# A recommender tower on one core: layers between the last products, prologue steps in another order, and strips of a regrouping written in a chain

## The chip, the cores and the metric

The kernel runs on one core of one Trainium2 chip. The metric is the device time of one execution in microseconds (us); lower is better. The time before is the median of three runs.

## The reference

For each of 2048 samples, 26 embedding rows of 128 numbers are looked up and joined with the sample's dense vector to 27 features. All products of two different features (351 of them) and the dense vector go through three layers.

```python
e = jnp.stack([tbl_0[ids[:, 0]], ..., tbl_25[ids[:, 25]]], axis=1)
all_emb = jnp.concatenate([bottom_output[:, None, :], e], axis=1)
gram = jnp.einsum('bfd,bgd->bfg', all_emb, all_emb)
z = gram[:, _TRIU_I, _TRIU_J]
h = jnp.concatenate([z, r_bottom_output], axis=1)
h = jnp.maximum(h @ W_top1 + b_top1, 0.0)     # 479 -> 512
h = jnp.maximum(h @ W_top2 + b_top2, 0.0)     # 512 -> 256
y = h @ W_top3                                # 256 -> 1
```

All data are float32.

## The kernel before

The batch is cut into NT = 16 tiles of P = 128 samples. The first seven chunks of the layers have two tiles each (chunk c has tiles 2c and 2c + 1); chunk 7 is tile 14 and chunk 8 (LAST) is tile 15.

**Features.** Ten small tables (HOT) lie in SBUF as a high and a low part. GpSimd gathers the rows of the other 16 tables (and of four of the ten for tiles 0, 1, 14 and 15) from HBM, four tables to a group, through a ring of ten slots (L375); a *turn* (t, g) transposes one such group on TensorE (L649), and ScalarE copies it to embT (L524). A *pick* p looks rows of one table in SBUF up for up to four tiles: VectorE makes one-hot columns in two or three parts (L446, three slots), TensorE multiplies them with the high and low part (L633, L634), ScalarE copies the result to hotT (L515). Turns and picks share three PSUM banks (featP). stage(t) on ScalarE brings the tile's dense vectors from botT (stage_bottom, L544) and its picked features from hotT (stage_picked, L533) into embT.

**Products.** gram(t, u) is a unit of 64 products of 27 x 27 (L666; 128 weight loads and 128 matmuls in the trace), for one half of a tile, in one of three PSUM banks (workP). It is copied to the tile gram (L381), by ScalarE for u = 0 and by VectorE for u = 1.

**Regrouping.** When all units of a chunk are copied, SyncE's queue writes the four strips of gram to HBM (write_products, L287) and reads pairs back as columns, zT (read_pairs, L296, three DMAs). The reads wait for all four writes (gram_out, L292) and for the last use of zT by the chunk ahead. The writes and reads of chunk 8 are shared by SyncE and ScalarE. The next chunk's copies into gram wait until all strips have landed.

**Layers.** hidden1(c, y) is half of the first layer (L683 for the dense part from botT, L687 for zT), hidden2(c) the second (L702), y(c) the third (L715). h1T and h2T hold one chunk each.

**Order.** All engines go through one list, STEPS, and each does its part of every step in that order: nothing overtakes on an engine. A window(t) has the turns of tile t, the picks that start at tile t + 1 and the layers that are due; last_windows() writes out the steps of tiles 14 and 15. SyncE does regroup(c) at the step gram(last tile of c, 1), the store at y, and at hidden1(c, 1) it waits for that step and loads the dense vectors of chunk c + 2 into the half of botT that is now free (load_bottom, L305 and L349 to L351; chunk 7's load brings those of chunk 8 too). stage(14) stands right behind gram(13, 1) and waits for the load of chunk 7 (L541).

The last steps before, from window 13 on (tile 13's turns and picks shortened):

```
turn 13.0, pick, turn 13.1, hidden1(5,1), turn 13.2, turn 13.3, picks, gram(13,0), pick, gram(13,1),
turn 14.0, 14.1, hidden2(5), turn 14.2, 14.3, 14.4, gram(14,0), y(5), gram(14,1),
turn 15.0, 15.1, 15.2, hidden1(6,0), turn 15.3, 15.4, hidden1(6,1), gram(15,0), gram(15,1),
hidden2(6), hidden1(7,0), y(6), hidden1(7,1), hidden2(7), y(7), hidden1(8,0), hidden1(8,1), hidden2(8), y(8)
```

## Time and profile before

| | before |
|---|---|
| median of 3 runs | 383.88 us (383.86 to 386.45) |
| profiled execution | 382.42 us |
| its span in the profile | 380.3 us |
| granted TensorE clock, mean | 0.987 |
| TensorE busy | 349.2 us (92%) |
| VectorE busy | 225.0 us (59%) |
| GpSimd busy | 260.5 us (68%) |
| ScalarE busy | 129.4 us (34%) |
| DMA | 36.69 MB, mean 96 GB/s |

The span is what the profile sees of the execution; some 2 us lie around it. A busy share near 90% for one engine says that its idle times are what is left to gain. In rows of the trace, a bracket at the end of a row is the idle time of that engine ahead of the row and what ended it; "issue" means that nothing the profile shows was waited for. PEclk is the granted clock as a share of full speed, 0.5 being 1.2 GHz.

### The profile page before, as it was taken

How to read it: one execution, taken by the hardware profiler on the slowest of the kernel's cores; microseconds unless marked ns; L12 is line 12 of the kernel's file. 1: busy time of each engine (PE TensorE's matmuls, PEld its weight loads, DVE VectorE, ACT ScalarE, POOL GpSimd, SP SyncE). 2: the span in 40 equal slices, each digit the busy share in tenths (PEclk: the TensorE clock that was granted, in tenths of full speed). 3: DMA queues.
4: the chain of work that ended last, by engine and by line, in shares of the span. 5: the costliest groups of instructions: out<-in, count | busy, mean ns of one | idle time of the engine just before them, and what ended most of it. 6: DMA issues, size and time to landing. Idle time of an engine off the chain costs nothing.

```text
span 380.3 us, 12734 instructions
## 1 busy us (share of the span) xinstructions
PE 349.2 (92%) x5788; PEld 298.8 (79%) x5788; DVE 225.0 (59%) x181; ACT 129.4 (34%) x233; POOL 260.5 (68%) x280
## 2 busy tenths in 40 slices
PE   0997999999999999999999999999999999949885
PEld 0876888787888788888788878888888889849775
DVE  5899999995663855598364826667163635101121
ACT  2566424252423242052423324133334242324000
POOL 6777777777777777777777777777777777772000
PEclk9999999999999999999999999999999999977999
DMA  7993521763223522263222722226223622453130
GB/s 186 252 247 88 134 54 49 223 137 94 50 72 84 146 59 65 54 127 104 57 71 52 154 77 70 57 64 153 69 68 72 157 60 69 91 142 63 30 57 1
DMA packets 44742, 36.69 MB, mean 96 GB/s; under 512 B 33465, under 2 KB 38531, under 8 KB 44689
## 3 DMA queue, kind: packets, MB, share of 16 engines
q1 hardware_dynamic: 34310, 17.79, 20.2%
q0 software_dynamic: 8704, 17.84, 17.8%
q8 instruction: 45, 0.74, 0.8%
q10 hardware_dynamic: 1675, 0.26, 0.4%
q14 instruction: 8, 0.07, 0.1%
HBM read 29.67 MB, written 6.20 MB: 94 GB/s over the span
## 4 chain that ended last, share of the span: by engine, by line
PE 79%; DMA 7%; issue 5%; POOL 5%; SPq 2%; DVE 1%; ACT 0%; DVEq 0%
PE featP L633 17%; PE featP L634 16%; PE workP L666 14%; PE workP L687 11%; PE workP L702 8%; PE featP L649 7%; POOL rows L375 5%; PE workP L683 4%; DMA scratch<-gram 3%; DMA zT<-scratch 2%; PE idsP L606 2%; DMA rows<-table,idx_all 1%; SPq L287 1%; SPq L296 1%; PE workP L715 1%
## 5 line engine op out<-in xcount | busy, mean ns | idle before, releaser
L375 POOL DMA_INDIRECT rows<-table,idx_all x272 | 259.6, 954 | 83.6 <-issue 81.4
L446 DVE TENSOR_TENSOR onehot<-idsP,rowid 125x1536 fp32r<-125x1536 f32 (+4 forms) x112 | 185.7, 1712 | 30.1 <-PE featP L634 29.0
L633 PE MATMUL featP<-onehot,hot_hi 125*128 125x512 f32 (+2 forms) x400 | 144.4, 369 | 6.7 <-DVE hot_lo L461 6.0
L634 PE MATMUL featP<-onehot,hot_lo 125*128 125x512 f32 (+2 forms) x400 | 140.0, 358 | 0.0
L633 PEld LDWEIGHTS featP<-onehot,hot_hi 125*128 125x128 f32 x400 | 78.1, 195 | 16.8 <-DVE hot_lo L461 6.3
L634 PEld LDWEIGHTS featP<-onehot,hot_lo 125*128 125x128 f32 x400 | 78.2, 196 | 7.5
L666 PEld LDWEIGHTS workP<-embT 128*32 128x32 f32 x4096 | 47.4, 111 | 28.7 <-issue 26.1
L666 PE MATMUL workP<-embT 128*32 128x27 f32 x4096 | 57.9, 197 | 12.7 <-issue 7.6
L515 ACT COPY hotT<-featP 128x512 f32<-128x512 f32 (+3 forms) x49 | 22.7, 474 | 93.8 <-PE featP L634 93.7
L381 DVE COPY gram<-workP 128x432 f32<-128x432 f32 x16 | 9.7, 607 | 66.8 <-PE workP L666 63.6
L687 PE MATMUL workP<-zT,weights 126*128 126x256 f32 (+1 forms) x216 | 48.2, 359 | 0.8 <-DMA zT<-scratch 0.8
L524 ACT COPY embT<-featP 128x512 f32<-128x512 f32 x68 | 37.9, 589 | 28.5 <-PE featP L649 28.2
L408 DVE TENSOR_SCALAR hidden<-workP,b_sb 128x256 f32<-128x256 f32 (+1 forms) x38 | 15.6, 452 | 50.4 <-PE workP L687 29.2
L687 PEld LDWEIGHTS workP<-zT,weights 126*128 126x128 f32 x216 | 38.0, 192 | 6.5 <-DMA zT<-scratch 1.9
L649 PE MATMUL featP<-ident,rows 128*128 128x128 f32 x272 | 39.6, 282 | 2.0 <-DMA rows<-table,idx_all 1.4
L649 PEld LDWEIGHTS featP<-ident,rows 128*128 128x128 f32 x272 | 32.2, 145 | 5.8 <-ACT embT L524 1.6
L533 ACT COPY embT<-hotT 128x512 f32<-128x512 f32 (+1 forms) x44 | 35.5, 868 | 0.0
L702 PE MATMUL workP<-hidden,weights 128*128 128x256 f32 (+1 forms) x144 | 29.7, 360 | 1.7 <-DVE hidden L408 1.6
L702 PEld LDWEIGHTS workP<-hidden,weights 128*128 128x128 f32 x144 | 24.6, 190 | 5.5 <-ACT ysb L381 1.0
L381 ACT COPY gram<-workP 128x432 f32<-128x432 f32 x16 | 8.3, 520 | 42.3 <-PE workP L666 42.3
L683 PE MATMUL workP<-botT,weights 128*128 128x256 f32 (+1 forms) x72 | 21.1, 375 | 0.0
L606 PE MATMUL idsP<-hot_idf,identR 128*128 128x512 f32 (+4 forms) x44 | 16.5, 379 | 3.3 <-DVE hot_idf L434 3.3
(33 smaller groups left out, 78.1 us busy)
## 6 DMA issues: line engine op xcount, KB each, us to landing
scratch<-gram SPq DMA_DIRECT2D x28, 189.0 KB
rows<-table,idx_all POOLq DMA_INDIRECT x272
zT<-scratch SPq DMA_DIRECT2D x21, 126.0 KB
weights<-table SPq DMA_DIRECT2D x3, 560.0 KB
embT<-table SPq DMA_DIRECT2D x2, 560.0 KB
botT<-bottom SPq DMA_DIRECT2D x8, 128.0 KB, 2.4
weights<-w SPq DMA_DIRECT2D x1, 1024.0 KB
scratch<-gram SPq DMA_DIRECT2D x6, 94.5 KB
```

The costliest lines, as they stand in the source:

```text
L375: nc.gpsimd.indirect_dma_start(rows[:, slot, m, :], None, tables[(COLD + HOT)[GROUP * g + m]], bass.IndirectOffsetOnAxis(ap=idx_all[:, k, ...
L446: nc.vector.tensor_tensor(onehot[:, j % 3, 0:hi - lo, 0:cols], idsP[0:HP, p % 2, 0:cols].unsqueeze(1).to_broadcast([HP, hi - lo, cols]), r ...
L524: nc.scalar.copy(embT[:, :, GROUP * g:GROUP * g + w], featP[:, feat_at(step), 0:w * P].rearrange("p (f b) -> p b f", f=w)).then_inc(feat_f ...
L533: return nc.scalar.copy(embT[:, :, NCOLD + a:NCOLD + b], hotT[:, a:b, at:at + P].rearrange("p f b -> p b f"))
L606: nc.tensor.matmul(idsP[:, p % 2, 0:cols], identR[0:rows_of, at:at + 1].to_broadcast([rows_of, P]), hot_idf[0:rows_of, 0:cols], start=True ...
L633: nc.tensor.matmul(acc, hot_hi[n][:, c, :], columns, start=c == 0, stop=False)
L634: last = nc.tensor.matmul(acc, hot_lo[n][:, c, :], columns, start=False, stop=c == CUT[n] - 1)
L649: last = nc.tensor.transpose(featP[:, feat_at(step), m * P:(m + 1) * P], rows[:, k % ROWS_RING, m, :], ident[:])
L666: last = nc.tensor.matmul(workP[32 * q:32 * q + 32, work_at(step), m * NF:(m + 1) * NF], embT[:, b, :], embT[:, b, 0:NF], start=True, stop ...
L683: nc.tensor.matmul(acc, w1_sb[:, 3, col], botT[:, half, cols], start=True, stop=False)
L687: last = nc.tensor.matmul(acc, w1_sb[0:K, kt, col], zT[0:K, kt, cols], start=False, stop=kt == 2)
L702: last = nc.tensor.matmul(acc, w2_sb[:, k, o * P:(o + 1) * P], h1T[:, k, 0:n], start=k == 0, stop=k == H1 // P - 1)
```

## The change

- **The end.** hidden1(5, 1) leaves window 13 and comes behind turn(14, 1). hidden2(5) follows turn(14, 4). Turns and layers stand between the two product units of tile 14 and of tile 15. In the last chunks hidden1(8, 0) comes ahead of hidden2(7), and hidden1(8, 1) ahead of y(7). For this the hidden layer of chunk 8 has the other half of h1T's columns (hidden_columns).
- **The prologue.** pick 5, the last of the first window, goes ahead of turn(0, 4); ScalarE stages most picked features of tile 0 before it and one table's after it, and two of its later table conversions (make_hi) come a step earlier.
- **The regrouping.** For chunks 0 to 7, each strip's write after the first waits until the one ahead has landed.
- **One more wait.** ScalarE's copy of turn(15, 0) waits for gram(14, 1), which now comes later than that turn.

The last steps after:

```
turn 13.0, pick, turn 13.1, pick, turn 13.2, 13.3, pick, gram(13,0), pick, gram(13,1),
turn 14.0, 14.1, hidden1(5,1), turn 14.2, 14.3, 14.4, hidden2(5), gram(14,0),
turn 15.0, 15.1, 15.2, gram(14,1), hidden1(6,0), turn 15.3, 15.4, y(5), gram(15,0), hidden1(6,1), gram(15,1),
hidden2(6), hidden1(7,0), y(6), hidden1(7,1), hidden1(8,0), hidden2(7), hidden1(8,1), y(7), hidden2(8), y(8)
```

```diff
--- before.py
+++ after.py
@@ -99,6 +99,12 @@
 
     at = P if c == LAST else 0
     return (c - 1 if c == LAST else c) % 2, slice(at, at + P * len(CHUNKS[c]))
+
+
+def hidden_columns(c):
+
+    at = P if c == LAST else 0
+    return slice(at, at + P * len(CHUNKS[c]))
 
 
 def columns_of(c):
@@ -210,6 +216,8 @@
 
             picks = [x for x in picks_from(t + 1) if t != 1 or x not in picks_from(2)[:2]]
             tower = tower_steps(t)
+            if t == NT - 3:
+                tower.remove(("hidden1", LAST - 3, 1))
             late = [x for x in tower if x[0] == "y"]
             tower = [x for x in tower if x[0] != "y"]
             steps = []
@@ -236,19 +244,18 @@
             steps = picks[:1]
             for k in range(len(rows) - 1):
                 steps += [picks[k + 1], rows[k]]
-            return steps + rows[-1:] + picks[NFIRST - 1:] + [("gram", 0, 0), first, ("gram", 0, 1), second]
+            return steps + picks[NFIRST - 1:] + rows[-1:] + [("gram", 0, 0), first, ("gram", 0, 1), second]
 
         def last_windows():
 
             c = LAST - 3
-            rows = turns(NT - 2)
-            steps = rows[:2] + [("hidden2", c, 0)] + rows[2:] + [("gram", NT - 2, 0), ("y", c, 0), ("gram", NT - 2, 1)]
-            rows = turns(NT - 1)
-            steps += rows[:3] + [("hidden1", c + 1, 0)] + rows[3:] + [("hidden1", c + 1, 1)]
-            steps += [("gram", NT - 1, 0), ("gram", NT - 1, 1)]
-            steps += [("hidden2", c + 1, 0), ("hidden1", c + 2, 0), ("y", c + 1, 0), ("hidden1", c + 2, 1),
-                      ("hidden2", c + 2, 0), ("y", c + 2, 0)]
-            return steps + [("hidden1", LAST, 0), ("hidden1", LAST, 1), ("hidden2", LAST, 0), ("y", LAST, 0)]
+            rows, next_rows = turns(NT - 2), turns(NT - 1)
+            steps = rows[:2] + [("hidden1", c, 1)] + rows[2:] + [("hidden2", c, 0), ("gram", NT - 2, 0)]
+            steps += next_rows[:3] + [("gram", NT - 2, 1), ("hidden1", c + 1, 0)] + next_rows[3:] + [("y", c, 0)]
+            steps += [("gram", NT - 1, 0), ("hidden1", c + 1, 1), ("gram", NT - 1, 1)]
+            steps += [("hidden2", c + 1, 0), ("hidden1", c + 2, 0), ("y", c + 1, 0), ("hidden1", c + 2, 1)]
+            return steps + [("hidden1", LAST, 0), ("hidden2", c + 2, 0), ("hidden1", LAST, 1), ("y", c + 2, 0),
+                            ("hidden2", LAST, 0), ("y", LAST, 0)]
 
         STEPS = first_window() + [x for t in range(1, NT - 2) for x in window(t)] + last_windows()
         STAGE_AFTER = {t: max([STEPS.index(("gram", t - 1, 1))] + [STEPS.index(("pick", p, 0)) for p in range(NPICK)
@@ -256,7 +263,7 @@
                        for t in range(1, NT)}
         FEAT = {x: k for k, x in enumerate(x for x in STEPS if x[0] in ("pick", "turn"))}
         WORK = {x: k for k, x in enumerate(x for x in STEPS if x[0] in ("gram", "hidden1", "hidden2", "y"))}
-        HI_AFTER = [("pick", NFIRST - 3, 0), ("turn", 0, NGROUP), ("pick", NFIRST - 1, 0)]
+        HI_AFTER = [("pick", NFIRST - 3, 0), ("turn", 0, NGROUP - 1), ("turn", 0, NGROUP)]
         ON_DVE = [x for x in WORK if x[0] == "hidden2" or x[0] in ("gram", "hidden1") and x[2] == 1
                   or x == ("hidden1", LAST - 2, 0)]
         ON_ACT = [x for x in WORK if x not in ON_DVE]
@@ -283,7 +290,9 @@
 
             n = G * len(CHUNKS[c])
             lines = scratch[c % 2, 0:(NF + 1) * NF * Q * n].rearrange("(i j q g) -> q i j g", j=NF, q=Q, g=n)
-            for q in strips:
+            for k, q in enumerate(strips):
+                if c < LAST and k > 0:
+                    eng.wait_ge(gram_out, 16 * (Q * c + k))
                 eng.dma_start(lines[q], gram[32 * q:32 * q + NF + 1, :, 0:n]).then_inc(gram_out, 16)
 
         def read_pairs(eng, c, parts):
@@ -401,7 +410,7 @@
                 return copy(eng, ysb[:, x % 2, 0:n // Q], workP[:, b, 0:n // Q])
             for k in range(2):
                 o = 2 * y + k
-                dst = (h1T if kind == "hidden1" else h2T)[:, o, 0:n]
+                dst = h1T[:, o, hidden_columns(x)] if kind == "hidden1" else h2T[:, o, 0:n]
                 bias = (b1_sb if kind == "hidden1" else b2_sb)[:, o:o + 1]
                 src = workP[:, b, k * CN:k * CN + n]
                 if eng is nc.vector:
@@ -520,6 +529,8 @@
 
                 step = ("turn", t, g)
                 act.wait_ge(feat_full, FEAT[step] + 1)
+                if t == NT - 1 and g == 0:
+                    act.wait_ge(work_full, WORK[("gram", t - 1, 1)] + 1)
                 w = WIDTH[GATHERS.index((t, g))]
                 nc.scalar.copy(embT[:, :, GROUP * g:GROUP * g + w],
                                featP[:, feat_at(step), 0:w * P].rearrange("p (f b) -> p b f", f=w)
@@ -548,7 +559,7 @@
             def stage(t):
 
                 if t == 0:
-                    stage_picked(0, 4, 8).then_inc(emb_staged, 1)
+                    stage_picked(0, 6, 7).then_inc(emb_staged, 1)
                     return
                 stage_bottom(t)
                 first = EXTRA.get(t, 0)
@@ -582,7 +593,8 @@
                     read_pairs(act, LAST, range(2, 3))
                 if step == ("pick", NFIRST - 2, 0):
                     act.wait_ge(lo_ready, 3)
-                    stage_picked(0, 8, NHOT)
+                    stage_picked(0, 4, 6)
+                    stage_picked(0, 7, NHOT)
                     stage_bottom(0)
                 if step == ("pick", NFIRST - 1, 0):
                     stage(0)
@@ -699,7 +711,7 @@
                 for o in range(H2 // P):
                     acc = workP[:, work_at(step), o * CN:o * CN + n]
                     for k in range(H1 // P):
-                        last = nc.tensor.matmul(acc, w2_sb[:, k, o * P:(o + 1) * P], h1T[:, k, 0:n],
+                        last = nc.tensor.matmul(acc, w2_sb[:, k, o * P:(o + 1) * P], h1T[:, k, hidden_columns(c)],
                                                 start=k == 0, stop=k == H1 // P - 1)
                         if o == H2 // P - 1 and k == H1 // P - 1:
                             last.then_inc(work_full, 1)
```

## Rows read from the trace of the kernel before

**Rows 1.** The page: busy time of each engine
```profile
PE 349.2 (92%) x5788; PEld 298.8 (79%) x5788; DVE 225.0 (59%) x181; ACT 129.4 (34%) x233; POOL 260.5 (68%) x280
```

**Rows 2.** Waits: who waited for what, us in total, times, longest
```profile
PEld workP L666 <- issue: 26.1, 74, 2.9
...
PEld workP L687 <- DMA zT<-scratch: 1.9, 3, 1.1
```

**Rows 3.** SyncE's queue in order of time: start us, us, what
```profile
83.73 2.33 SPq L296 DMA_DIRECT2D zT<-scratch  x3
...
126.93 2.34 SPq L296 DMA_DIRECT2D zT<-scratch  x3
...
172.25 2.35 SPq L296 DMA_DIRECT2D zT<-scratch  x3
...
299.67 2.34 SPq L296 DMA_DIRECT2D zT<-scratch  x3
...
316.66 0.34 SPq L305 DMA_DIRECT2D botT<-bottom  x1
328.01 4.17 SPq L287 DMA_DIRECT2D scratch<-gram  x4
335.56 2.52 SPq L296 DMA_DIRECT2D zT<-scratch  x3
```

**Rows 4.** TensorE in order of time, around hidden1(c, 0) of three chunks
```profile
90.93 0.38 PE L687 MATMUL workP<-zT,weights 126*128 126x256 f32 x1
...
132.66 0.60 PE L687 MATMUL workP<-zT,weights 126*128 126x256 f32 x2
...
179.94 0.38 PE L687 MATMUL workP<-zT,weights 126*128 126x256 f32 x1
```

**Rows 5.** DMA views from 328.0, 328.9 (two rows) and 335.9 us
```profile
DMA  4893000000000009974799998888788978888778
...
DMA  0078699888978778899779999999999999772064
...
q1 hardware_dynamic: 3080, 0.77, 61.6%
...
q8 instruction: 1, 0.02, 5.1%
```

**Rows 6.** The chain that ended last, around chunk 5's regrouping
```profile
301.27 3.75 DMA zT<-scratch
```

**Rows 7.** Busy time by stretch: engines, then PEclk, DMA share, GB/s
```profile
336.80:347.00 10.20, 7.15 (x191) 6.69 (x192) 0.61 (x1) 3.87 (x8) 6.23 (x7) 0.50 0.47 111
```

**Rows 8.** TensorE in order of time, from hidden2(5) to the end
```profile
328.57 3.69 PE L702 MATMUL workP<-hidden,weights 128*128 128x256 f32 x16
...
332.10 1.47 PE L649 MATMUL featP<-ident,rows 128*128 128x128 f32 x12
...
338.48 0.63 PE L666 MATMUL workP<-embT 128*32 128x27 f32 x29 [2.82 <-issue]
...
342.03 0.86 PE L666 MATMUL workP<-embT 128*32 128x27 f32 x48 [1.37 <-issue]
...
357.48 1.07 PE L666 MATMUL workP<-embT 128*32 128x27 f32 x103 [1.69 <-issue]
...
367.15 2.02 PE L702 MATMUL workP<-hidden,weights 128*128 128x128 f32 x16 [0.79 <-DVE hidden L408]
```

**Rows 9.** ScalarE behind gram(13, 1), and botT's loads from issue to landing
```profile
327.38 0.43 ACT L544 COPY embT<-botT 128x128 f32<-128x128 f32 x1 [1.62 <-PE workP L666]
...
328.94 1.05 ACT L524 COPY embT<-featP 128x512 f32<-128x512 f32 x2
...
DMA to landing us min/median/max: 2.3/2.4/11.7
```

**Rows 10.** The prologue: VectorE and TensorE in order of time
```profile
30.41 7.61 DVE L446 TENSOR_TENSOR onehot<-idsP,rowid 125x1536 fp32r<-125x1536 f32 x5
...
38.32 1.51 PE L666 MATMUL workP<-embT 128*32 128x27 f32 x128 [1.59 <-ACT embT L533]
```

## The prediction

> **What bounds the kernel now.** I read the page first: TensorE is busy for 92% of the span, VectorE for 59%, and the columns of the other engines leave room as well [rows 1]. So every microsecond in which TensorE is made to wait is added to the span, and every one that it is spared is taken off. Then the waits: the largest idle time that TensorE's weight loads have in the middle of work is "issue" ahead of the products of L666 (26.1 us in 74 pieces, most of them 0.2 us), and three times the first layer waited for its regrouped inputs, zT, 1.9 us in all [rows 2]. The reader is to see two things there: TensorE now and then runs out of instructions inside a product unit, and zT already arrives only just in time. SyncE's queue, in order of time, shows what a regrouping takes: four writes issued within 4.17 us (L287), then three reads (L296) when all four have landed, 7.55 us after the first was issued [rows 3]. The first matmul of the first layer that needs zT starts at 90.93, 132.66 and 179.94 us for chunks 0, 1 and 2 [rows 4].
>
> **The chained strips (L286, write_products).** This is the part that decides. Before, four strips of 189 KB go out together. After, each waits until the one ahead has landed. How long is one strip alone? The trace has no such strip, so I put it together. The DMA slices from 328.0 us on (0.0875 us each) are empty from the fifth to the fifteenth: nothing moves until about 329.3 us, 1.3 us after the issue at 328.01. The slices from 328.9 us on (0.175 us each) thin out at about 335.2 us, so four strips move in 5.9 us, 1.5 us each; and the reads follow at 335.56, 0.4 us after the last bytes [rows 3, 5]. One alone is then 1.3 + 1.5 + 0.4 = 3.2 us, with 0.1 us for SyncE to go on: 3.3 us. The lower bound leaves out the last 0.5 us (2.8 us); an upper one is 3.6 us. Four take 13.2 us for 7.55: the reads of every full chunk start 5.7 us later (3.6 to 6.9).
>
> What lies between that and TensorE? In chunk 5 the reads are issued from 299.67 us on, and the last of them, issued at 301.27, took 3.75 us: zT is there at 305.02, 5.35 us after the first issue [rows 3, 6]. Chunk 0: reads at 83.73, zT at 89.1, needed at 90.93: 1.8 us to spare. Chunk 1: 126.93 + 5.35 = 132.3 against 132.66: 0.4. Chunk 2: 172.25 + 5.35 = 177.6 against 179.94: 2.3. Chunks 3, 4 and 5 are the three that waited already [rows 2]: nothing to spare. TensorE runs in order, so hidden1(c, 0) stands still with all picks and turns behind it. Sum over six chunks: 6 x 5.7 - 1.8 - 0.4 - 2.3 = **+29.7 us** (+17 to +37).
>
> The Trainium skill, in "DMA: Bandwidth & Descriptors", section "Anatomy of one DMA - SWDGE (gpsimd) path", gives a fit of 2.0 us plus the bytes at 436 GB/s for one DMA on that path; by it a strip would be an estimated 2.4 us, the chain 9.8 us, and the six chunks would lose about 9 us instead. The slices here show 1.5 us for the bytes alone, and I stay with them.
>
> **The clock behind these waits.** The one long gap in the trace, 2.82 us within gram(14, 0), up to 338.48 us, was followed by a stretch at half clock (1.2 GHz) from 336.8 to 347.0 us [rows 7, 8]. TensorE was busy for 7.15 us of it; done at full clock, matmuls that stream wide would take half, the narrow products hardly less, and I put the cost at 2.3 us. The new waits are 3.3 to 5.7 us long, as long or longer. What is behind them is dense work, so the clock should return sooner. I take 1.5 us for each: **+9 us**; nothing at the one end, 3.5 us each (+21) at the other.
>
> **The end, first part: a load that is moved past a regrouping.** hidden1(5, 1) moves from window 13 to behind turn(14, 1). SyncE goes through the same list, and it issues load_bottom(7) at that step. Before, this load was issued at 316.66 us, ahead of the regrouping of chunk 6; after, it is queued behind all of regroup(6): four chained strips and three reads. And stage_bottom(14) on ScalarE, the first thing after gram(13, 1), waits for just this load (bottom_in of half 1, fourth load). Behind that wait stand ScalarE's copies of turns 14; with three featP banks TensorE can do turns 14.0 to 14.2 and hidden1(5, 1), then waits at turn(14, 3). Count from the issue of the first strip, 328.01 us before: the strips have landed at +13.2; three reads are issued in 2.5 us, +15.7; the load lands 2.4 us after its issue when alone, but behind the reads, which land at +18.6, so I take +19.3. ScalarE then needs 328.94 - 327.38 = 1.6 us of staging and 0.5 us for the first copy: +21.4 [rows 3, 9]. Before, turn(14, 3) started at 332.5, a third into the 12 transposes that began at 332.10, which is +4.5, with hidden1(5, 1) and hidden2(5) both done; after, hidden2(5) (3.7 us) is still ahead [rows 8]. 21.4 + 3.7 - 4.5, less some 3.5 us of hidden1(5, 1) (as many matmuls of as many columns), which left window 13: **+17.1 us** (+13 to +19).
>
> **The end, second part: layers between the products.** From turn(14, 3) on, the gaps of instruction supply may go: 2.82 and 1.37 us in the units of tile 14, 4.2 us, and with them the half of the old slow stretch that fell on the transposes there, 1.2 us [rows 8]. Against it, after some 17 us of standing, TensorE resumes slow; I charge 3 us. Sum **-2.4 us** (-5 to +1). In the last part, chunk 7's strips are chained too. The copies of gram(15, 0) and (15, 1) wait until all four have landed (gram_out), about 0.8 + 4 x 3.2 us (half the bytes, as many pieces) after gram(14, 1), while TensorE needs the bank for hidden2(6) some 11 us after it: +2.8 us. SyncE is then late with the strips of chunk 8 and hidden1(8, 0) comes right behind hidden1(7, 1): +1.8 us of waiting for zT. What is spared: two of the four 0.79 us waits for a layer's copy and half of a third, 1.9 us, and the 1.69 us gap in gram(15, 1) [rows 8]. Together **+1.0 us** (-3 to +4).
>
> **The instruction supply, which speaks for the change.** While the old strips moved (328.9 to 335.9 us) the DMA queues carried 3080 packets of the strips and no instruction block; the block came between 335.9 and 337, right when they were done, and TensorE stood in gram(14, 0) until 338.48 [rows 5, 8]. Spaced strips give such a block a place. In the middle of the kernel that is worth nothing after the change, because zT is later than any of these gaps.
>
> The Trainium skill, in "Runtime: NRT & Kernel Launch", section "Instruction fetch mechanics", has instructions arrive in blocks of 16 KiB by a DMA queue of the engine's own, the cost of a boundary mostly hidden. The block's size agrees with the row (0.02 MB in one packet); that it is hidden does not hold in this trace, where 2.82 us were open. By the page, spacing the strips would give back nothing.
>
> **The prologue.** pick 5 goes ahead of turn(0, 4), whose rows come late, so that the wait for them is filled. pick 5 needs two one-hot parts; VectorE works without a break from 30.41 us, five parts in 7.61 us, so these two are there at 31.9 and 33.5 us. The pick ends at about 35.0, the turn at 35.6, its copy at 36.2, and gram(0, 0) starts at about 36.3 instead of 38.32 [rows 10]. The staging copy after pick 5 shrinks from four tables to one. VectorE goes on without a break behind it, so some of these 2 us are given back: **-1.5 us** (0 to -2.0). Storing the hidden layer of chunk 8 in the other columns costs nothing; it is what lets hidden1(8, 0) go ahead of hidden2(7).
>
> **Sum.** -1.5 + 29.7 + 9 + 17.1 - 2.4 + 1.0 = +52.9 us. On the profiled execution, span 380.3 us in a run of 382.4, that is a span of 433.2 and a run of 435.3. The median of the runs shown is 1.5 us above that run: 383.9 + 52.9 = **437 us**.
>
> **Rivals.** *The same waits with no price in clock, and short strips.* If a strip alone takes 2.8 us, chunks lose 17 us, the clock nothing, the load 13 us: 383.9 - 1.5 + 17 + 13 - 3 = 409 us. For it: the new waits would come nearer to the gaps of 1.37 and 1.69 us; against it: the slices. Chance 0.08. *Half clock after each wait as long as the old stretch.* 3.5 us a wait and more in the end: 437 + 12 + 5 = 454 us. For it is the one stretch that there is; against it, that a further gap of 1.37 us fell into it. Chance 0.12. *Only the end pays.* If zT had room that the three old waits hide (a read that becomes 5 us faster on quiet queues), the middle costs under 5 us and the time is 383.9 - 1.5 + 5 + 15 = 402 us. The reads took about the same for all chunks, so 0.04. *The other side: instruction supply.* One mechanism: the strips hold back the blocks of instructions, and their spacing frees them everywhere. Its place is L666, its price at most the 26.1 us in weight loads' idle time, of which I grant 9 us; with 2.3 us of clock and 1.5 us of prologue that gives 371 us. It decides only if a strip alone lands in 7.55 / 4 = 1.9 us, so that nothing arrives later, and the moved load is not waited for. The 1.3 us of silence and 1.5 us of bytes exclude the first nearly. Chance 0.03. *The change does nothing, because each strip has landed before the next is issued:* four are issued in 4.17 us and land after 7.5 [rows 3]; 0.01.
>
> **Numbers.** Forecast 0.72, the rest as given; a difference under 1% is about what a measurement of this kernel can't tell from none. The range takes in the short strips and most of the slow-clock case: 409 to 454 us. Slower by over 1%: 0.72 + 0.08 + 0.12 + 0.04 = 0.96, less 0.01 for what I overlook: 0.95. Within 1%: 0.02. Faster: 0.03.
>
> **What would show it.** In the profile after: writes L287 of a full chunk one by one, about 3.3 us apart; the first matmul of L687 of chunks 0 to 5 idle for 3 to 6 us with zT as its releaser, 30 us in total; granted clock at half behind each; ScalarE's L544 once waiting for botT for about 19 us near the end, and TensorE standing at L649 in turn(14, 3); no gap over 1 us in the product units of tile 14; gram(0, 0) at about 36.3 us. The forecast is wrong if L287 comes every 2 us, or if L544 does not wait.

## The result and the profile after

| | before | after |
|---|---|---|
| median of the runs timed together (4 and 4) | 383.87 us | 438.62 us |
| ratio, 95% interval | 1 | 1.142 (1.134 to 1.149) |
| profiled execution | 382.42 us | 440.46 us |
| its span | 380.3 us | 438.3 us |
| granted TensorE clock, mean | 0.987 | 0.918 |

The changed kernel is slower by 54.75 us (forecast +52.9 us, 437 us). The page of its profile, busy time by engine, the PEclk row of section 2, and the first row of section 4 (the chain that ended last, by engine):

```profile
PE 362.7 (83%) x5788; PEld 307.3 (70%) x5788; DVE 225.5 (51%) x181; ACT 129.1 (29%) x234; POOL 261.5 (60%) x280
...
PEclk9999999988999599996999889996999599559999
...
PE 46%; DMA 33%; DVE 12%; SPq 4%; issue 3%; ACT 2%; DVEq 0%; ACTq 0%
```

TensorE has the same 5788 matmuls as in [rows 1] and is busy 13.5 us longer. That is the clock (PEclk shows six dips and a long one near the end), less what the product units took less time for: 51.7 us for 57.9. The other 44.5 us are idle time, and a third of the last chain is now DMA. The waits (who waited for what, us in total, times, longest) say for what:

```profile
PE workP L699 <- DMA zT<-scratch: 37.0, 7, 8.9
...
ACT embT L555 <- DMA botT<-bottom: 20.9, 1, 20.9
...
PEld workP L678 <- issue: 17.6, 60, 1.2
```

L699 is the old L687, L555 the old L544, L661 the old L649, L678 the old L666, L714 the old L702. SyncE's queue, in order of time (L296 is now the write, L305 the read, L314 the load of botT), answers to [rows 3]:

```profile
75.89 11.20 SPq L296 DMA_DIRECT2D scratch<-gram  x4
...
89.73 2.75 SPq L305 DMA_DIRECT2D zT<-scratch  x3
...
327.67 11.49 SPq L296 DMA_DIRECT2D scratch<-gram  x4
...
342.05 2.34 SPq L305 DMA_DIRECT2D zT<-scratch  x3
...
368.49 10.99 SPq L296 DMA_DIRECT2D scratch<-gram  x4
...
382.04 2.34 SPq L305 DMA_DIRECT2D zT<-scratch  x3
384.43 0.47 SPq L314 DMA_DIRECT2D botT<-bottom  x1
```

From the first write to the first read it is 13.8, 14.4 and 13.6 us in these three chunks (0, 5 and 6), and 14.1 us as a mean of the seven chunks with full strips: 3.5 us a strip. Four together took 7.55 us in chunk 6 [rows 3] and 7.8 us as a mean of the same seven. The last row is the moved load: issued at 316.66 us before, it now stands at 384.43 us behind a chain and three reads, 15.94 us after the chain's first write. TensorE in order of time, the first chunk, the sixth, and the stretch around the load, answers to [rows 4] and [rows 8]:

```profile
95.48 2.93 PE L699 MATMUL workP<-zT,weights 126*128 126x256 f32 x6 [4.25 <-DMA zT<-scratch]
...
347.41 2.93 PE L699 MATMUL workP<-zT,weights 126*128 126x256 f32 x6 [8.88 <-DMA zT<-scratch]
...
350.87 1.46 PE L699 MATMUL workP<-zT,weights 126*128 126x256 f32 x6
...
389.30 1.97 PE L661 MATMUL featP<-ident,rows 128*128 128x128 f32 x8 [16.91 <-ACT embT L535]
391.07 5.62 PE L714 MATMUL workP<-hidden,weights 128*128 128x256 f32 x16
396.62 1.29 PE L678 MATMUL workP<-embT 128*32 128x27 f32 x128
...
401.09 0.59 PE L678 MATMUL workP<-embT 128*32 128x27 f32 x45 [0.88 <-issue]
```

Six matmuls of L699 take 2.93 us behind a wait and 1.46 us once the clock is back. The clock itself, busy time by stretch (span; PE, PEld, DVE, ACT, POOL; then granted clock, DMA share, GB/s):

```profile
94.70:101.60 6.90, 6.12 (x14) 4.54 (x14) 0.00 (x0) 0.00 (x0) 5.07 (x7) 0.51 0.22 55
142.50:152.80 10.30, 5.87 (x14) 4.54 (x14) 0.00 (x0) 0.00 (x0) 7.70 (x9) 0.50 0.32 89
...
374.60:389.20 14.60, 0.00 (x0) 0.00 (x0) 0.00 (x0) 2.07 (x5) 0.00 (x0) 0.50 0.33 70
389.30:395.10 5.80, 5.80 (x18) 4.99 (x19) 0.00 (x0) 2.08 (x4) 0.00 (x0) 0.50 0.01 3
```

In these waits the granted clock is at half, 1.2 GHz, while TensorE stands, and it stays there for the first 3 to 6 us of the dense work behind them.

**Where the 58.0 us of span went.** The two traces, mark by mark:

| stretch | change, us | forecast, us |
|---|---|---|
| up to gram(1, 1) | -0.2 | -1.5 |
| from there to the end of hidden1(5, 0): six waits for zT, clock included | +44.2 | +38.7 |
| to turn(14, 3), equal work compared: the moved load | +16.4 | +17.1 |
| to the second unit of tile 14 | -4.4 | -2.4 |
| the last part | +2.0 | +1.0 |
| sum | +58.0 | +52.9 |

The table is made from the profiled executions, the changed one being the slowest of its four. The six waits at hidden1(c, 0) are 4.25, 6.91, 4.04, 5.60, 5.83 and 8.88 us, 35.5 in all, 34.7 more than before; the forecast's additions were 3.9, 5.3, 3.4 and three of 5.7.

### The profile page after: what moved, and what is told of

It reads as the page before. It is cut to its first block, busy times and chain, and to the rows that moved or that the text cites. A ratio compares the mean times of both kernels' runs of the same rounds, so it can differ in the third digit from the quotient of the medians.

```text
span 438.3 us, 12736 instructions
## 1 busy us (share of the span) xinstructions
PE 362.7 (83%) x5788; PEld 307.3 (70%) x5788; DVE 225.5 (51%) x181; ACT 129.1 (29%) x234; POOL 261.5 (60%) x280
## 4 chain that ended last, share of the span: by engine, by line
PE 46%; DMA 33%; DVE 12%; SPq 4%; issue 3%; ACT 2%; DVEq 0%; ACTq 0%
DMA scratch<-gram 26%; PE workP L699 10%; DVE onehot L455 8%; PE featP L645 8%; PE featP L646 7%; PE workP L678 7%; PE workP L714 6%; DMA zT<-scratch 6%; PE featP L661 3%; SPq L305 3%; DVE hot_lo L470 2%; PE workP L695 2%; DVE gram L390 1%; DMA embT<-table 1%; ACT embT L544 1%
## 5 line engine op out<-in xcount | busy, mean ns | idle before, releaser
L699 PE MATMUL workP<-zT,weights 126*128 126x256 f32 (+1 forms) x216 | 61.5, 431 | 37.0 <-DMA zT<-scratch 37.0
L699 PEld LDWEIGHTS workP<-zT,weights 126*128 126x128 f32 x216 | 46.3, 233 | 47.1 <-DMA zT<-scratch 39.8
L678 PEld LDWEIGHTS workP<-embT 128*32 128x32 f32 x4096 | 43.9, 109 | 19.2 <-issue 17.6
L678 PE MATMUL workP<-embT 128*32 128x27 f32 x4096 | 51.7, 195 | 4.7 <-issue 1.5
L661 PE MATMUL featP<-ident,rows 128*128 128x128 f32 x272 | 39.4, 280 | 17.2 <-ACT embT L535 16.9
L417 DVE TENSOR_SCALAR hidden<-workP,b_sb 128x256 f32<-128x256 f32 (+1 forms) x38 | 15.6, 451 | 72.0 <-PE workP L714 46.1
L661 PEld LDWEIGHTS featP<-ident,rows 128*128 128x128 f32 x272 | 31.8, 143 | 21.3 <-ACT embT L535 17.2
L544 ACT COPY embT<-hotT 128x512 f32<-128x512 f32 (+3 forms) x45 | 35.3, 847 | 0.1
L714 PE MATMUL workP<-hidden,weights 128*128 128x256 f32 (+1 forms) x144 | 32.5, 384 | 2.1 <-ACT gram L390 1.5
L714 PEld LDWEIGHTS workP<-hidden,weights 128*128 128x128 f32 x144 | 27.0, 210 | 5.7 <-ACT gram L390 1.7
L419 ACT ACTIVATE hidden<-workP,b_sb 128x256 f32<-128x256 f32 (+1 forms) x16 | 6.3, 444 | 74.3 <-PE workP L699 66.4
L695 PE MATMUL workP<-botT,weights 128*128 128x256 f32 (+1 forms) x72 | 23.7, 415 | 0.3 <-ACT hidden L419 0.3
## 6 DMA issues: line engine op xcount, KB each, us to landing
scratch<-gram SPq DMA_DIRECT2D x6, 94.5 KB
```

Of the source, the lines that this page charges most:

```text
L544: return nc.scalar.copy(embT[:, :, NCOLD + a:NCOLD + b], hotT[:, a:b, at:at + P].rearrange("p f b -> p b f"))
L661: last = nc.tensor.transpose(featP[:, feat_at(step), m * P:(m + 1) * P], rows[:, k % ROWS_RING, m, :], ident[:])
L678: last = nc.tensor.matmul(workP[32 * q:32 * q + 32, work_at(step), m * NF:(m + 1) * NF], embT[:, b, :], embT[:, b, 0:NF], start=True, stop ...
L695: nc.tensor.matmul(acc, w1_sb[:, 3, col], botT[:, half, cols], start=True, stop=False)
L699: last = nc.tensor.matmul(acc, w1_sb[0:K, kt, col], zT[0:K, kt, cols], start=False, stop=kt == 2)
L714: last = nc.tensor.matmul(acc, w2_sb[:, k, o * P:(o + 1) * P], h1T[:, k, hidden_columns(c)], start=k == 0, stop=k == H1 // P - 1)
```

## The experiments

A ratio is given as it was measured against the runs of the kernel before that stood beside it. It differs by up to 0.7% from the quotient of the two medians (e5: 1.124, where 427.27 / 382.69 is 1.116), so a difference between two kernels below holds to 1 to 3 us.

**Which part costs what.** Two kernels split the change: e1 is the changed kernel without the chain, e2 the kernel before with the chain alone.

e1:

```diff
-            for k, q in enumerate(strips):
-                if c < LAST and k > 0:
-                    eng.wait_ge(gram_out, 16 * (Q * c + k))
+            for q in strips:
                 eng.dma_start(lines[q], gram[32 * q:32 * q + NF + 1, :, 0:n]).then_inc(gram_out, 16)
```

> The changed kernel with the four strips issued together again. Theory (the chain makes zT late for chunks 0 to 5, the moved load of botT costs the rest): the 44 us of the middle and the late strips of chunk 7 go; the moved load stays, but behind 7.6 us of strips instead of 14.1, so ScalarE still waits some 13 us for botT near the end and TensorE stands about 10 us at turn(14, 3). In all 387 us (384 to 391). Rival (the moved load and the new order of the end carry most of the loss, the chain little): above 400 us, with a wait for botT near the 20.9 us of the changed kernel.

e2, on the kernel before:

```diff
-            for q in strips:
+            for k, q in enumerate(strips):
+                if c < LAST and k > 0:
+                    eng.wait_ge(gram_out, 16 * (Q * c + k))
```

> The kernel before with the chain alone. Theory: the same 44 us in chunks 0 to 5 (seven or so us idle or at half clock behind each hidden1(c, 0)), about 1 us for zT of chunk 6, and back the 2.8 us gap in gram(14, 0) with its slow stretch: 424 us (418 to 430), and no wait for botT. Rival (the waits for zT hit only together with the new order): under 405 us.

e1: 389.78 us, ratio 1.013 (1.006 to 1.020). e2: 427.74 us, ratio 1.112 (1.105 to 1.120), against 383.45 us for the kernel before beside them. The chain alone is +44.3 us, the rest alone +6.3 us, both together +54.75 us: 4 us more than their sum (6 us by the ratios). Only together does the load stand behind a chain, which is one part of these 4 us; they were not divided further. In e1 (its waits, and SyncE's queue around the load):

```profile
ACT embT L553 <- DMA botT<-bottom: 16.0, 1, 16.0
```

```profile
325.51 4.15 SPq L294 DMA_DIRECT2D scratch<-gram  x4
...
335.47 0.47 SPq L312 DMA_DIRECT2D botT<-bottom  x1
```

In the changed kernel it was issued 15.94 us after the first strip, here 9.96 us after it. Even so ScalarE waits 16.0 us for the load (some 13 expected), and TensorE stands 11.9 us. In e2 the waits for zT are those of the changed kernel, and nobody waits for botT:

```profile
PE workP L689 <- DMA zT<-scratch: 36.8, 7, 9.0
```

**The end with the layer left in window 13.** e4 is e1 with hidden1(5, 1), and so the load, where they were; e5 is the same with the chain.

```diff
-            if t == NT - 3:
-                tower.remove(("hidden1", LAST - 3, 1))
...
-            steps = rows[:2] + [("hidden1", c, 1)] + rows[2:] + [("hidden2", c, 0), ("gram", NT - 2, 0)]
+            steps = rows + [("hidden2", c, 0), ("gram", NT - 2, 0)]
```

> The changed kernel without the chain and with hidden1(5, 1) kept in window 13, so that the load of botT goes ahead of the regrouping as before; everything else of the new end and prologue stays. Theory: no wait for botT; gaps in gram(14, 1) and gram(15, 1) and two and a half waits for a layer's copy go, 5 us: 379 us (376 to 382). Rival (the new end order costs by itself, as chunk 6's zT is late for an earlier hidden1(6, 0)): 384 us or more.

> The changed kernel with hidden1(5, 1) kept in window 13; the chain stays. Theory: the wait for botT (16 us net) goes, but now hidden1(6, 0) comes some 12 us after gram(13, 1) while the chained strips and reads need 20 us, so about 8 us of waiting for zT of chunk 6, with slow matmuls behind it, take its place: 429 us (425 to 433). Rival (the moved load is all there is to the end): 422 us.

e4: 381.81 us, 0.997 (0.994 to 1.000); e5: 427.27 us, 1.124 (1.115 to 1.133), beside 382.69. So the moved load costs 389.78 - 381.81 = 8.0 us without the chain. Between kernels of different sets, the changed one is 11.4 us above e5: less than the 16.4 us of the table, because in e5 TensorE arrives early at hidden1(6, 0) and waits there for zT instead, 7.44 us (about 8 expected). Its waits show one more than the changed kernel's:

```profile
PE workP L697 <- DMA zT<-scratch: 43.3, 8, 8.9
```

e4 came out 3 us above what I expected. Its units of tile 14 are not free of gaps, and behind them TensorE waits for two things more (TensorE in order of time):

```profile
335.92 0.45 PE L674 MATMUL workP<-embT 128*32 128x27 f32 x31 [1.11 <-issue]
...
340.89 0.59 PE L674 MATMUL workP<-embT 128*32 128x27 f32 x45 [1.74 <-issue]
...
347.75 0.63 PE L657 MATMUL featP<-ident,rows 128*128 128x128 f32 x4 [2.17 <-DMA rows<-table,idx_all]
...
366.36 0.94 PE L695 MATMUL workP<-zT,weights 126*128 126x128 f32 x6 [1.45 <-DMA zT<-scratch]
...
368.75 2.85 PE L710 MATMUL workP<-hidden,weights 128*128 128x128 f32 x16
```

The two gaps of supply are 2.85 us together, for the 4.19 us of [rows 8]. TensorE reaches the turns of tile 15 before GpSimd's rows have come (2.17 us), and hidden1(8, 0) before its zT (1.45 us); behind that hidden2(7) runs at half clock, 2.85 us for the 2.02 of [rows 8].

**The prologue alone, and the end alone.** e3 is the kernel before with the four edits of the prologue; e10 is e4 with these taken back.

```diff
-            return steps + rows[-1:] + picks[NFIRST - 1:] + [("gram", 0, 0), first, ("gram", 0, 1), second]
+            return steps + picks[NFIRST - 1:] + rows[-1:] + [("gram", 0, 0), first, ("gram", 0, 1), second]
...
-        HI_AFTER = [("pick", NFIRST - 3, 0), ("turn", 0, NGROUP), ("pick", NFIRST - 1, 0)]
+        HI_AFTER = [("pick", NFIRST - 3, 0), ("turn", 0, NGROUP - 1), ("turn", 0, NGROUP)]
...
-                    stage_picked(0, 4, 8).then_inc(emb_staged, 1)
+                    stage_picked(0, 6, 7).then_inc(emb_staged, 1)
...
-                    stage_picked(0, 8, NHOT)
+                    stage_picked(0, 4, 6)
+                    stage_picked(0, 7, NHOT)
```

> The kernel before with the prologue's part alone. From the profile after: gram(0, 0) starts 1 us sooner, and by the end of tile 1 only 0.2 us of it is left, since VectorE's one-hot parts set the pace there: 383.7 us (382.5 to 384.5). Rival, as predicted blind: 1.5 us stay, 382.4 us.

> The kernel of e4 with the old prologue: the new end alone, hidden1(5, 1) kept, no chain. Theory: the gaps of instruction supply that the new end closes are given back as a wait of 2.2 us for the rows of the last turn, since GpSimd's gathers run without a break to the end, and of 2.8 us for zT of chunk 8: within 1 us of the kernel before, 383 us. Rival (the parts of e4 add up, the end brings 1.5 us or more): under 381.5 us.

e3: 381.94 us beside 383.45, 0.996 (0.993 to 0.999): -1.5 us. It is the forecast's figure (-1.5), and lies outside the 382.5 to 384.5 us that I had expected of this run. e10: 381.98 us beside 382.91, 0.997 (0.994 to 0.999): the end alone gives 0.9 us. Both are small, and both intervals only just leave out "no change".

**A better end.** e9 is e4 with hidden2(7) ahead of hidden1(8, 0), so that it covers the reads of chunk 8.

```diff
-            return steps + [("hidden1", LAST, 0), ("hidden2", c + 2, 0), ("hidden1", LAST, 1), ("y", c + 2, 0),
+            return steps + [("hidden2", c + 2, 0), ("hidden1", LAST, 0), ("y", c + 2, 0), ("hidden1", LAST, 1),
```

> The kernel of e4 (new end with hidden1(5, 1) kept in window 13, new prologue, no chain) with hidden2(7) ahead of hidden1(8, 0) again, and y(7) between the halves of hidden1(8). Theory: in e4 hidden1(8, 0) stood 2.8 us for a copy and for zT of chunk 8 and slow matmuls followed; hidden2(7) fills that wait: 3 us less than e4, 379 us, 1.3% under the kernel before. Rival (the end is bound by when zT of chunk 8 lands, whatever stands ahead of it): as e4, 382 us.

379.90 us beside 382.91: 0.991 (0.988 to 0.995), faster than both kernels. TensorE in e9:

```profile
364.35 2.02 PE L710 MATMUL workP<-hidden,weights 128*128 128x128 f32 x16 [1.44 <-ACT ysb L386]
366.44 0.83 PE L695 MATMUL workP<-zT,weights 126*128 126x128 f32 x6
```

hidden2(7) is back at 2.02 us and zT is there when it is done. How much of the 1.9 us between e4 and e9 is this step is not certain: their intervals touch, and the wait for GpSimd's rows, which the step does not bear on, was 0.95 us in e9's trace and 2.17 us in e4's.

**What the clock costs.** e6 is the changed kernel with repeated matmuls of the dense part ahead of hidden1(c, 0), 9 to 19 for each wait, so that TensorE works while it waits. The repeats' result is overwritten.

```diff
+                    for _ in range([9, 15, 9, 12, 13, 19, 0, 0, 0][c] if y == k == 0 else 0):
+                        nc.tensor.matmul(acc, w1_sb[:, 3, col], botT[:, half, cols], start=True, stop=True)
                     nc.tensor.matmul(acc, w1_sb[:, 3, col], botT[:, half, cols], start=True, stop=False)
```

> The changed kernel with 9, 15, 9, 12, 13 and 19 extra matmuls ahead of the first one of hidden1(c, 0) of chunks 0 to 5: the dense part computed again and again, 0.43 us each, so that the wait for zT is filled with work and no result changes. Theory (behind each wait the clock is at half and this costs about 16 us beside the idle 37 us): 423 us (418 to 428), granted clock at full through the middle. Rival (the waits cost their idle time alone, the clock next to nothing): 437 to 441 us.

427.13 us, 1.120 (1.112 to 1.128): 11.5 us below the changed kernel by the medians (8 us by the ratios), though a full chain takes as long as there (14.0 us as a mean). I had expected 423; not every wait was filled. Its PEclk row, its waits, and TensorE at the one place in the middle that kept a longer gap:

```profile
PEclk9999999999999999999999999998999999659989
```

```profile
PE workP L701 <- DMA zT<-scratch: 5.1, 4, 2.5
```

```profile
292.94 2.93 PE L701 MATMUL workP<-zT,weights 126*128 126x256 f32 x6 [2.52 <-DMA zT<-scratch]
```

Five dips are gone; chunk 4's 2.52 us are left, and its six matmuls take 2.93 us. The product unit behind hidden1(5, 0) starts at 339.77 us in e6 and at 352.26 us in the changed kernel: 12.5 us were given back in the middle, some 2 us a wait, and one of the six is still there. The full price shows when the products are taken out of TensorE's busy time in the middle (busy time by stretch as above, all instructions and then the products of L666 or L678 alone, before and after):

```profile
75.00:308.29 233.29, 228.54 (x3732) 191.96 (x3728) 141.21 (x102) 78.23 (x144) 176.31 (x188) 1.00 0.36 88
75.00:308.29 233.29, 39.07 (x2697) 31.26 (x2693) 1.00 0.36 88
...
74.80:352.26 277.46, 239.79 (x3739) 199.62 (x3730) 141.33 (x102) 78.20 (x144) 189.91 (x202) 0.91 0.33 77
74.80:352.26 277.46, 34.72 (x2704) 29.25 (x2695) 0.91 0.33 77
```

Everything but the products was busy 205.07 us for 189.47: 15.6 us longer at the lower clock, 2.6 us a wait. The products took 4.3 us less.

**Half a chain.** e7 is the kernel before with one wait, ahead of the third strip: strips 0 and 1 together, then 2 and 3.

```diff
-            for q in strips:
+            for k, q in enumerate(strips):
+                if c < LAST and k == 2:
+                    eng.wait_ge(gram_out, 16 * (Q * c + k))
```

> The kernel before with half the chain: strips 0 and 1 together, then, when both have landed, 2 and 3. Theory: the reads start 9.7 us after the first write instead of 7.55; chunks 3, 4 and 5 wait 2.2 us more, chunk 1 1.8 us, chunks 0 and 2 next to nothing: 8.5 us of idle time, 392 us (389 to 396) if the clock keeps up at waits under 3 us. Rival (every such wait brings the half clock): 400 us or more.

399.77 us, 1.050 (1.043 to 1.057): outside the 389 to 396 us that I expected, and at the rival's 400. SyncE's queue in e7, chunks 3 and 4:

```profile
211.50 6.56 SPq L289 DMA_DIRECT2D scratch<-gram  x4
...
221.30 2.44 SPq L298 DMA_DIRECT2D zT<-scratch  x3
...
258.95 8.60 SPq L289 DMA_DIRECT2D scratch<-gram  x4
...
270.65 2.35 SPq L298 DMA_DIRECT2D zT<-scratch  x3
```

Two pairs take 9.8 to 10.0 us in chunks 1, 2 and 3, near the 9.7 that I had, but 11.70 and 11.25 us in chunks 4 and 5, and 10.5 us as a mean of the seven full ones. So a single wait for landing adds 2.8 us to the 7.8 that four strips together take. The bytes are the same; by the slices of [rows 5], what is paid again is the silence ahead of them and the landing. The two late chunks carry the miss. TensorE waited 0.75, 0.77, 1.58, 4.36 and 4.66 us for zT in chunks 0, 1, 3, 4 and 5, and the six matmuls behind it took 2.93 us only in the last two; behind the three short waits they took 1.56 us. So not every such wait brought the half clock, as the rival had it. Why chunks 4 and 5 landed late was not tested.

**Do the strips hold back TensorE's instructions?** The forecast said so of the gap in gram(14, 0) [rows 5]. In e8, built on the kernel before, the strips write 9 of 27 columns of each block (the scratch is filled once from the weights, so most products in zT are not the tile's own): a third of the data, at the same places of the program.

```diff
-                eng.dma_start(lines[q], gram[32 * q:32 * q + NF + 1, :, 0:n]).then_inc(gram_out, 16)
+                eng.dma_start(lines[q][:, 0:9, :], gram[32 * q:32 * q + NF + 1, 0:9, 0:n]).then_inc(gram_out, 16)
...
+            for b in range(2):
+                sp.dma_start(scratch[b, :].rearrange("(p n) -> p n", p=P), weights[:, 0:(NF + 1) * (NF + 1) * 2]
+                             ).then_inc(scratch_set, 16)
```

> The kernel before with each strip's write cut to 9 of its 27 columns of features (the rest of the scratch is filled once with other numbers at 67 us, so the result is not the reference's). Theory now (the late instruction block in gram(14, 0) does not come from the strips, since with chained strips it was as late, 6.8 us): the gap of 2.4 to 3 us in gram(14, 0) and the half clock behind it stay, only the waits for zT go, 1.2 us: 382.3 us (381 to 384). Rival, as predicted blind (the strips hold the block back): no gap over 1.5 us in gram(14, 0), no slow stretch, 377 us.

380.78 us, 0.995 (0.991 to 0.999), just under the 381 to 384 us expected. The gap stays. TensorE in e8, SyncE's queue in e8, and one DMA queue of it from 328 to 334 us (packets, MB, share):

```profile
334.12 0.63 PE L672 MATMUL workP<-embT 128*32 128x27 f32 x29 [2.54 <-issue]
```

```profile
323.41 1.73 SPq L288 DMA_DIRECT2D scratch<-gram  x4
327.13 2.35 SPq L297 DMA_DIRECT2D zT<-scratch  x3
```

```profile
q1 hardware_dynamic: 405, 0.39, 20.1%
```

The reads start at 327.13, so all four short strips had landed 4.4 us before the gap began at 331.58, and what was left on the queue was 405 packets at 20.1% for the 3080 at 61.6% of [rows 5]. Still 2.54 us are open. e2 says the same from the other side. There the strips are spaced; TensorE, and the DMA engines' busy share in 40 slices from 375.2 to 381.9 us with the queues' packets:

```profile
384.36 0.42 PE L668 MATMUL workP<-embT 128*32 128x27 f32 x28 [2.25 <-issue]
```

```profile
DMA  0188889898922920000000006898988960000000
...
q1 hardware_dynamic: 1540, 0.39, 37.0%
```

Between two strips the engines idle for some 1.5 us, and for 1.2 us more up to 381.9 us, and no instruction packet moves; it starts at 381.96 us. Nor does a busy queue keep the block away. In e7 the gap is there too; TensorE, and the DMA queues from 351.5 to 352.5 us:

```profile
354.33 0.42 PE L668 MATMUL workP<-embT 128*32 128x27 f32 x28 [2.67 <-issue]
```

```profile
q1 hardware_dynamic: 523, 0.13, 84.4%
q8 instruction: 1, 0.02, 5.6%
```

Here the block's packet starts in the midst of the strips' packets, at 351.99 us, 0.3 us after the gap began, and takes the 0.9 us that it takes in the trace before. TensorE stood 2.67 us all the same.

## Why the forecast came out as it did

**The chain.** Right in mechanism and place: e2 alone is +44.3 us. The term mis-sized is the strip: 3.3 us in the working, 3.5 us measured (14.1 / 4), inside the range of 2.8 to 3.6. With 6.55 us of delay (14.1 less 7.55) in place of 5.7 the six waits come to 34.8 us; 34.7 were added. The agreement is a little too good: against the mean of 7.8 us before, the delay was 6.3 us. The Trainium skill's fit ("DMA: Bandwidth & Descriptors", section "Anatomy of one DMA - SWDGE (gpsimd) path"), by which I had an estimated 9.8 us for a chain, is given for GpSimd's path, and the 14.1 us of these rows on SyncE's queue do not agree with it; the slices of the trace before were the better source. Single waits were off by more: chunk 5 had 8.88 us for 5.7. There the work between the first write and the wait took 10.9 us (327.67 to 338.53), and 12.6 us before (291.77 to 304.40), so TensorE came sooner. The traces show where: up to the product unit ahead of hidden1(5, 0) it is 8.6 us in both, but from there to the dense part of hidden1(5, 0) 1.5 us for 3.3 (336.29 to 337.83, and 300.38 to 303.71 with a gap of 0.40 us in it). With the delay of 6.45 us in this chunk and the 0.66 us that it waited before, this is the whole of the 8.88.

**The clock.** Right that each of these waits is followed by half clock, and that the price is below the 3.5 us of the rival. The size was low. The term mis-sized is the 1.5 us a wait, +9 in all, taken below the 2.3 us of the one old stretch because dense work was expected to bring the clock back sooner; the busy times give 2.6 us and 15.6, and e6 gave 12.5 back with one wait left. What made up for a part of it is a term that the forecast did not have: the product units of the middle took 4.3 us less. Waits 34.7, clock 15.6, products -4.3 and other gaps some -1.8: the middle's 44.2 us against 38.7.

**The moved load.** Right, though it shows nowhere in the list of TensorE's work: ScalarE waited 20.9 us (about 19 expected), TensorE stood 16.91 us in turn(14, 3), net +16.4 for +17.1. e1 and e4 show that it costs 8.0 us without the chain, and that leaving hidden1(5, 1) in its place is enough to take it away.

**The layers between the products.** -4.4 us for -2.4, but with another account: gram(14, 0) ran in 1.29 us with no gap, and 0.88 us stayed open in the next unit. The clock cost what I had charged, 3 us: 5.62 - 3.69 = 1.9 us in hidden2(5), and 0.9 us in the eight transposes ahead of it (1.97 us; eight take 1.04 us from 405.17 us on). What I had left out is that the two units became quicker beside their gaps: with the 0.82 us ahead of the first they took 4.9 us before, and 2.8 us now. The last part was +2.0 for +1.0: TensorE waited 1.55 us ahead of hidden2(6) for the 2.8 of the working, and 1.46 us for zT of chunk 8 (1.8), but the clock was at half again behind the second (0.51 over the 3.5 us from 425.8 us), which I had charged nowhere in this part. That this end gives little even without its two handicaps (e10: 0.9 us) I had not worked out: GpSimd's rows and the reads of chunk 8 are next in line and take the gain back.

**The prologue.** gram(0, 0) starts 1.0 us earlier in the changed kernel, not 2.0. TensorE in order of time there, to set beside [rows 10]:

```profile
37.30 1.81 PE L678 MATMUL workP<-embT 128*32 128x27 f32 x128 [1.02 <-ACT embT L535]
```

Only 0.2 us of it were left at gram(1, 1) in this execution, yet e3's median is 1.5 us below its base. One execution is too few for this: gram(1, 1) starts at 72.2 to 72.9 us in the seven traces with the new prologue, and at 72.7 to 73.8 in the five with the old one, 0.7 us later as a mean. So some 0.7 us are left there; e3's interval (0.3 to 2.5 us) takes that in, and its other 0.8 us are not shown.

**The instruction supply: wrong.** The step that failed is "while the old strips moved ... no instruction block; the block came ... right when they were done", read as cause and effect. It was a coincidence in time: in the trace before, the last packet of the strips starts at 335.16 us and the block's at 335.99 us, with 0.8 us between them. e8 has the strips out of the way 4.4 us before and the gap stays at 2.54 us; e2 leaves the engines empty between strips and the gap is 2.25 us; in e7 the block moves among the strips' packets and the gap is 2.67 us. In these traces, the one before and e4's, TensorE goes on 1.4 to 1.6 us after the block's packet is done, whatever else moves. The gap was 1.11 us in e4, where more layers lie ahead of the unit, and nothing in e1 and in the changed kernel, where TensorE has stood for 11.9 and 16.9 us shortly before. In the latter one packet of instructions, and nothing else, moved from 389 to 394 us (DMA packets and queue), and gram(14, 0) followed at 396.62 without a gap:

```profile
DMA packets 1, 0.02 MB, mean 3 GB/s; under 512 B 0, under 2 KB 0, under 8 KB 0
...
q8 instruction: 1, 0.02, 1.1%
```

The Trainium skill ("Runtime: NRT & Kernel Launch", section "Instruction fetch mechanics") has blocks of 16 KiB and a boundary mostly hidden: the size agrees with the 0.02 MB of this packet; on the hiding, the 2.54 us of e8 go against it at this one boundary. What makes this one block late, when its neighbours are not, stays open; padding the program ahead of it by single instructions was not tried.

**The total.** The medians differ by 1.6 us from the forecast, and this is partly luck: the profiled execution was the slowest of the four, its span is 5.1 us above the forecast span of 433.2, and the middle's 5.5 us too little were only in part made up by the load and tile 14 (2.7 us too much). Within the middle, too, the clock's missing 6.6 us were hidden in part by the quicker products.

## What to carry to other kernels

A wait for landing between DMAs that could go out together pays the fixed part again (here 3.5 us a strip one by one, 1.9 us a strip together); before adding one, follow the last of the group to its first reader and look how much room is there. When a step is moved in a list that all engines follow, look at every queue in it: here the new end's loss came not from the matmuls that moved but from one load that slid behind a regrouping. And a wait of TensorE can cost more than its length: behind waits of 2.5 us and more the work ran at half clock for several us here, 2.6 us a wait on top. When a gap ends just when something else does, look for a run in which the two fall apart before calling one the cause of the other.

## What was new of the hardware

- A gap of 2.52 us was enough for half clock behind it (e6), and at waits of 4.25 and 6.91 us the granted clock was 0.51 and 0.50 over 7 and 10 us, waiting included. Wide matmuls doubled (2.93 for 1.46 us). Single waits of 0.75 to 1.58 us in e7 left the clock as it was, while 1.38 and 1.45 us close together in e4 did not.
- Some product units were faster than usual: 128 matmuls in 1.29 us (396.62 us) where [rows 10] has 1.51 and most units 1.8. It is not the standing ahead of them alone: the unit behind the 6.91 us wait took 1.83 us (153.02), and e6, with the wait filled, has 1.29 us too (339.77). The "issue" idle of the weight loads fell from 26.1 to 17.6 us with the change, and the products of the middle took 4.3 us less. What sets their pace was not tested.
- The block of instructions that is late in gram(14, 0) takes 0.89 to 0.94 us, as one packet, in six traces, and as long among the strips' packets (0.89 us in e7) as beside a quiet queue (0.94 us in e8). TensorE goes on 1.4 to 1.6 us after it.
- A strip of half the bytes in as many pieces is little quicker: in chunk 7 of the changed kernel it is 11.7 us from the first write (402.40) to the first read (414.10), 2.9 us a strip of 94.5 KB against 3.5 us for 189 KB.
